# Reordering a graph-attention kernel: chunk-end sums, the split of e, the divisor, the tail's projections and one load

## The chip, the cores and the metric

The kernel runs on one core of one Trainium2 chip. The metric is the device time of one execution in microseconds (us). The kernel before takes 243.14 us in the median of three runs (242.45 to 243.92). Nothing else runs on the chip.

## The reference

One layer of a gated graph network over 2048 nodes with 256 features. The adjacency matrix is 2048 x 2048, holds zeros and ones, and serves both branches:

```python
type_sum = adj @ x                       # both branches use the same adj
attn_a = sigmoid(concat([type_sum, x], 1) @ Wa.T + ba)
attn_b = sigmoid(concat([type_sum, x], 1) @ Wb.T + bb)
h = x @ W_sa
scores = (h @ a_sa[0, :256])[:, None] + (h @ a_sa[0, 256:])[None, :]
e = where(adj != 0, exp(-leaky_relu(scores, 0.01)), 0)
x_a = (e / (sum(e, 1) + 1e-5)) @ h
x_b = adj @ (x @ W_gcnb) + b_gcnb
out = layernorm(x + sigmoid(attn_a * x_a + attn_b * x_b))
```

## The kernel before

**Tiling.** The rows of the output are cut into 4 chunks of 512. For each chunk the kernel runs over 16 tiles of 128 source nodes, so there are 64 units, worked on as 32 pairs; 8 pairs (`CPAIRS`) make a chunk. For each unit TensorE transposes a 512 x 128 piece of adj (`transpose_adj`, into `tp_bank`), ScalarE copies it as fp32r (`copy_adj`, into `a_t`) and a second time scaled (`scale_adj`, into `aq_t`), VectorE makes the edge weights from it (`edge_weights`, into `e_t`), ScalarE rounds a pair of those to their high part (`high_e`, into `e_hi`) and VectorE subtracts to get the low part (`low_e`, into `e_lo`). TensorE then sums over nodes: `sum_adj` adds x (high and low part) times adj into the banks `acc[A0]` and `acc[A1]`; `sum_e_high` and `sum_e_low` add x times e into `acc[E0]` and `acc[E1]`.

**End of a chunk.** The four sums leave PSUM as a high and a low part: `high_sums` on ScalarE (`t_hi`), `low_sums` on VectorE (`t_lo`). The next chunk's first `sum_adj` waits until `t_lo` of the A banks is made, and its first `sum_e_high` until `t_lo` of the E banks is. Each of the chunk's 4 blocks of 128 rows is then projected by `project(c, b, TO_G)` (W_gcnb and the gate vectors) and `project(c, b, TO_H)` (W_sa), in the gaps between pairs of the next chunk, at its pairs 0, 2, 4 and 5 (`PROJECT_AT`).

**The divisor.** The row sums of e are made by DMA: GpSimd's queue adds each pair of `e_t` into one of two halves of `den_parts` (`add_to_den`). `join_den` on VectorE joins them into `den_sum`, `denominators` on TensorE sums that over partitions, and `over_den` takes u / (sum + 1e-5). GpSimd may overwrite `den_parts` for the next chunk only after `join_den`.

**After the projection.** `gate_sums` (VectorE) makes z, `gates` (ScalarE) the sigmoid and the gated half, `scale_attn` and `mix_block` (VectorE) the mix, `squash` (ScalarE) its sigmoid, `residual` (GpSimd) adds x, `statistics` (VectorE), `deviation` (GpSimd), `shift_of` (VectorE) and `normalise` (ScalarE) are the layer norm, and SyncE's queue stores the block. The last chunk's four blocks have nothing to hide behind: they are the tail.

**Order.** Each engine has a program of its own, written out by hand as a loop over k = 0 to 31, and the engines meet at semaphores. An engine executes its instructions strictly in the order written. A "pass k" of TensorE is: `sum_adj` of pair k+1, transposes of pair k+2, `sum_e_high` and `sum_e_low` of pair k, and perhaps a projection. The engines ScalarE and VectorE handle pair k in their iteration k. Buffers: `a_t` 6 units, `aq_t` 4 units, e 3 pairs, raw adj 5 pieces.

**Loads.** SyncE's queue loads W_sa, then x and adj pieces in turn; the vector a_sa (broadcast to all partitions, `a_bc`) is loaded from ScalarE's queue. VectorE needs W_sa and a_bc for its first work (`vecs`), from which the scores follow.

## Time and profile before

| | |
|---|---|
| median of three runs | 243.14 us (242.45 to 243.92) |
| the profiled execution's own time | 243.98 us |
| its span, first to last instruction | 242.2 us |
| mean granted TensorE clock | 0.948 |
| busy (page, part 1): PE, DVE, ACT, POOL | 209.8, 162.0, 144.5, 48.9 us |

PE is TensorE's matmuls, PEld its weight loads, DVE is VectorE, ACT is ScalarE, POOL is GpSimd, SP is SyncE. The profile is one execution; the 1.8 us between its span and its own time lie around the instructions. A row of a timeline gives the start (us from the span's start), the length of a group of like instructions, the engine, the line of the kernel, output <- inputs, and in brackets how long the engine sat idle before it and what ended that.

### The profile page before, as it was taken

To read this page: it belongs to the slowest core of one execution; us is meant where nothing else is said; L and a number is where in the kernel's file an instruction comes from. 1 tells how busy PE (TensorE), PEld (TensorE's weight loads), DVE (VectorE), ACT (ScalarE), POOL (GpSimd) and SP (SyncE) were. 2 spreads that over 40 slices of the span, in tenths; PEclk is the share of its full clock that TensorE was granted. 3 is DMA by queue.
4 is the path that set the end of the run, shared out by engine and by line. 5 is a ranking of instruction groups with operands and counts; after the bars stand their busy time and mean duration, and the time that the engine had idled before them with its cause. 6 is when DMAs were issued, how large, how long until landed. Compare 5 with 4: busy or idle time off the path is not lost.

```text
span 242.2 us, 3523 instructions
## 1 busy us (share of the span) xinstructions
PE 209.8 (87%) x1172; PEld 170.8 (71%) x1172; DVE 162.0 (67%) x399; ACT 144.5 (60%) x262; POOL 48.9 (20%) x76
## 2 busy tenths in 40 slices
PE   5287998998959999997949999998959999998770
PEld 5265786876748888885738888885738888887570
DVE  0679979768593677767586686766465565678562
ACT  2189578666771748467706748477706758584524
POOL 3010111120011222220132222220031222222043
PEclk9779999999979999999979999999989999999975
DMA  4999999885535729695523949662024426272002
GB/s 144 384 330 379 379 295 284 249 210 147 173 156 108 217 43 223 148 248 120 195 85 114 266 86 204 164 141 57 22 87 141 89 56 139 56 156 65 22 0 87
DMA packets 19441, 39.15 MB, mean 162 GB/s; under 512 B 2016, under 2 KB 7008, under 8 KB 19424
## 3 DMA queue, kind: packets, MB, share of 16 engines
q0 software_dynamic: 4608, 16.78, 32.7%
q1 hardware_dynamic: 14672, 21.89, 25.7%
q10 hardware_dynamic: 144, 0.26, 0.5%
q8 instruction: 9, 0.15, 0.2%
q14 instruction: 8, 0.07, 0.1%
HBM read 20.06 MB, written 2.10 MB: 91 GB/s over the span
## 4 chain that ended last, share of the span: by engine, by line
issue 34%; PE 19%; DVE 17%; ACT 14%; POOL 10%; DMA 4%; POOLq 0%; DVEq 0%; ACTq 0%
PE acc L319 5%; PE acc L333 4%; ACT a_t L445 4%; ACT aq_t L453 4%; POOL den_parts L809 3%; DVE e_t L605 3%; PE acc L341 3%; DMA w_raw<-in_L_gnn_W_sa_dram 3%; POOL rstd L801 3%; POOL y L797 3%; ACT e_hi L460 2%; DVE early L588 2%; DVE t_lo L630 2%; DVE e_lo L613 2%; DMA den_parts<-e_t 2%
## 5 line engine op out<-in xcount | busy, mean ns | idle before, releaser
L333 PE MATMUL acc<-e_hi,x_parts 128*128 128x512 f32 x256 | 70.3, 419 | 8.8 <-DVE t_lo L630 8.8
L605 DVE SCALAR_TENSOR_TENSOR e_t<-w_row,p_col,aq_t 128x512 f32<-128x512 f32 x64 | 45.3, 748 | 40.9 <-ACT aq_t L453 37.6
L319 PE MATMUL acc<-a_t,x_parts 128*128 128x512 f32 x256 | 65.2, 397 | 4.2 <-DVE t_lo L630 3.4
L333 PEld LDWEIGHTS acc<-e_hi,x_parts 128*128 128x128 f32 x256 | 47.5, 196 | 18.7 <-issue 9.2
L319 PEld LDWEIGHTS acc<-a_t,x_parts 128*128 128x128 f32 x256 | 46.9, 190 | 15.4 <-issue 5.6
L445 ACT ACTIVATE a_t<-tp_bank 128x512 fp32r<-128x512 bf16 x64 | 34.6, 593 | 22.6 <-PE tp_bank L306 22.4
L613 DVE TENSOR_TENSOR e_lo<-e_t,e_hi 128x1024 fp32r<-128x1024 f32 x32 | 39.6, 1237 | 3.5 <-ACT e_hi L460 1.3
L453 ACT ACTIVATE aq_t<-tp_bank,q_col 128x512 f32<-128x512 bf16 x64 | 40.7, 697 | 0.1
L341 PE MATMUL acc<-e_lo,x_parts 128*128 128x512 f32 x128 | 36.2, 406 | 2.5 <-DVE e_lo L613 2.5
L809 POOL DMA_DIRECT2D den_parts<-e_t x24 | 20.9, 870 | 79.8 <-DVE e_t L605 77.4
L460 ACT ACTIVATE e_hi<-e_t 128x1024 fp32r<-128x1024 f32 x32 | 34.6, 1080 | 0.0
L341 PEld LDWEIGHTS acc<-e_lo,x_parts 128*128 128x128 f32 x128 | 25.2, 200 | 9.3 <-DVE e_lo L613 3.6
L497 ACT ACTIVATE attn<-z 128x2 f32<-128x2 f32 x16 | 3.2, 202 | 33.2 <-DVE z L681 33.1
L361 PE MATMUL post_bank<-w_parts,t_hi 128*128 128x256 f32 (+1 forms) x104 | 20.9, 293 | 1.7 <-DVE t_lo L630 1.7
L306 PEld LDWEIGHTS tp_bank<-ident_b,raw 128*128 128x128 bf16 x256 | 15.3, 102 | 8.0 <-issue 8.0
L306 PE MATMUL tp_bank<-ident_b,raw 128*128 128x128 bf16 x256 | 20.6, 226 | 0.0
L801 POOL TENSOR_TENSOR rstd<-var_eps,minus_half 128x1 f32<-128x1 f32 x16 | 9.6, 602 | 47.9 <-DVE var_eps L705 47.9
L361 PEld LDWEIGHTS post_bank<-w_parts,t_hi 128*128 128x128 f32 x104 | 17.3, 197 | 2.8 <-issue 2.1
L512 ACT ACTIVATE y_out<-y,shift,rstd 128x256 f32<-128x256 f32 x12 | 7.2, 596 | 19.1 <-DVE shift L710 19.1
L361 PE MATMUL post_bank<-w_parts,t_lo 128*128 128x256 f32 (+1 forms) x52 | 15.1, 291 | 0.0
L657 DVE CUSTOM_DVE_ANT_0 gate_products<-x_sb,gate_rows 128x256 f32<-128x256 f32 x32 | 15.0, 505 | 0.0
L815 POOL DMA_DIRECT2D den_parts<-e_t x8 | 4.9, 610 | 48.2 <-DVE den_sum L624 30.0
(84 smaller groups left out, 185.4 us busy)
## 6 DMA issues: line engine op xcount, KB each, us to landing
raw<-in_adj_dram SPq DMA_DIRECT2D x16, 1024.0 KB, 8.6
den_parts<-e_t POOLq DMA_DIRECT2D x32, 512.0 KB, 5.0
x_sb<-in_x_dram SPq DMA_DIRECT2D x4, 512.0 KB, 10.1
out_dram<-y_out SPq DMA_DIRECT2D x12, 128.0 KB, 3.6
out_dram<-raw SPq DMA_DIRECT2D x4, 128.0 KB, 1.7
early<-in_L_gnn_a_sa_dram ACTq DMA_DIRECT2D x1, 256.0 KB, 5.8
w_raw<-in_L_gnn_W_sa_dram SPq DMA_DIRECT2D x1, 256.0 KB, 6.4
w_raw<-in_L_gnn_W_gcnb_dram SPq DMA_DIRECT2D x1, 256.0 KB, 12.1
```

What stands on the lines that cost most here:

```text
L306: mm = nc.tensor.transpose(adj_t(2 * k + i)[:, b * P:(b + 1) * P], tops[:, b, at * P:(at + 1) * P], ident_b[:, :])
L319: mm = nc.tensor.matmul(acc[A0 + h][:, :], x_parts[:, part, t, h * P:(h + 1) * P], a_t[:, u % A_SLOTS, :], start=(t == 0 and part == HI), ...
L333: nc.tensor.matmul(acc[E0 + h][:, :], x_parts[:, part, t, h * P:(h + 1) * P], e_hi[:, k % E_PAIRS, i, :], start=(t == 0 and part == HI), s ...
L341: mm = nc.tensor.matmul(acc[E0 + h][:, :], x_parts[:, HI, t, h * P:(h + 1) * P], e_lo[:, k % E_PAIRS, i, :], start=False, stop=(t == T - 1))
L361: mm = nc.tensor.matmul(bank_[:, 0:width], of_t[:, first + k, rows], w_parts[:, of_w, to, k, 0:width], start=(k == 0 and of_t is t_hi and ...
L445: nc.scalar.activation(a_t[:, u % A_SLOTS, :], adj_t(u), ACT.Copy).then_inc(a_ready, 1)
L453: nc.scalar.activation(aq_t[:, u % AQ_SLOTS, :], adj_t(u), ACT.Copy, scale=q_col[:, u % T:u % T + 1]).then_inc(aq_ready, 1)
L460: nc.scalar.activation(e_hi[:, k % E_PAIRS, :, :].rearrange("p i m -> p (i m)"), e_t[:, k % E_PAIRS, :, :].rearrange("p i m -> p (i m)"), ...
L605: nc.vector.scalar_tensor_tensor(out=e_t[:, k % E_PAIRS, i, :], in0=w_row[:, c, :], scalar=p_col[:, u % T:u % T + 1], in1=aq_t[:, u % AQ_S ...
L613: nc.vector.tensor_tensor(e_lo[:, k % E_PAIRS, :, :], e_t[:, k % E_PAIRS, :, :], e_hi[:, k % E_PAIRS, :, :].bitcast(F32), ALU.subtract).th ...
L801: nc.gpsimd.tensor_tensor(rstd[:, q, :], var_eps[:, q, :], minus_half[:, :], ALU.pow).then_inc(rstd_ready, 1)
L809: pool.dma_start(den_parts[:, i, :, :].rearrange("p i m -> p (i m)"), e_t[:, k % E_PAIRS, :, :].rearrange("p i m -> p (i m)"), accum_op=AL ...
```

## The change

- **Sums first.** At the first iteration of a new chunk ScalarE makes `t_hi` of the A banks, and VectorE `t_lo`, ahead of the copies and edge weights of that pair; before they came after them. For the E banks (second iteration) they now follow the scaled copies and edge weights at once, ahead of the rounding of e and of `join_den`. `high_sums` starts on the first bank as soon as that bank's half is summed (`a0_summed`, `e0_summed`), and `sum_e_high` runs bank by bank, so it needs the second bank's `t_lo` four matmuls later.
- **e's high part in its own pair.** `high_e(k)` and `low_e(k)` stand in iteration k; before, in iteration k+1.
- **Divisor joined later.** `join_den` comes after `low_e`, and TensorE's `denominators` after the projection to G.
- **Tail.** Only blocks 0 and 1 of the last chunk are projected to G before `sum_e_high(31)`; blocks 2 and 3 after `sum_e_low(31)`. The last sigmoid (`squash` of block 3) comes before the first `normalise`.
- **Loads and start.** a_bc goes from ScalarE's queue to SyncE's, between W_sa and x. Eight more dummy transposes stand after `spread_vecs`.
- **Smaller moves.** `normalise` after the scaled copies, GpSimd's `residual` ahead of `deviation` and of the divisor's DMA, `gate_dots` one iteration earlier, `high_w` and `low_w` after the split of e.

The core of the diff:

```diff
             sp.dma_start(w_raw[:, TO_H, :, 0:d], w_sa.rearrange("(k p) n -> p k n", p=P)).then_inc(w_sa_loaded, 16)
+            sp.dma_start(a_bc[:, :], a_sa[0, :].partition_broadcast(P)).then_inc(a_loaded, 16)
...
             def sum_e_high(k):
-                for i in range(2):
-                    t = (2 * k + i) % T
-                    for h in range(KH):
-                        if t == 0 and c:
-                            pe.wait_ge(t_lo_ready, 4 * (c - 1) + 3 + h)
+                for h in range(KH):
+                    if k % CPAIRS == 0 and c:
+                        pe.wait_ge(t_lo_ready, 4 * (c - 1) + 3 + h)
+                    for i in range(2):
+                        t = (2 * k + i) % T
...
             spread_vecs()
+            for _ in range(WARM_UP // 2):
+                nc.tensor.transpose(acc[E1][:, 0:P], ident_f[:, :], ident_f[:, :])
...
+                    project(pc, pb, TO_G)
                     if pb == 0:
                         denominators(pc)
-                    pe.wait_ge(t_lo_ready, 4 * pc + 2)
-                    project(pc, pb, TO_G)
...
-            for b in range(BLOCKS):
+            for b in range(2):
                 project(LAST, b, TO_G)
             sum_e_high(PAIRS - 1)
...
             sum_e_low(PAIRS - 1)
+            for b in range(2, BLOCKS):
+                project(LAST, b, TO_G)
```

ScalarE's loop in the new version (VectorE's has the same shape: mix, `low_sums` A, edge weights, `low_sums` E, statistics, `gate_dots`, `low_e`, `join_den`, shift, z):

```python
                mixed = blocks_at(k - AHEAD - 1)
                if mixed is not None:
                    gates(*mixed)
                if c and at == 0:
                    high_sums(c - 1, A0)
                copy_adj(k)
                scale_adj(k)
                if c and at == 1:
                    high_sums(c - 1, E0)
                # then normalise, squash, loads' high parts, and last
                high_e(k)
```

**ScalarE at the first chunk's end**, before (iterations 8 and 9, as issued; `x2` is two in a row):

```order
L445 ACTIVATE a_t<-tp_bank0 128x512 [waits a_used,adjT_in_psum]
L445 ACTIVATE a_t<-tp_bank0 128x512 [waits a_used]
L453 ACTIVATE aq_t<-tp_bank0,q_col 128x512 [waits e_ready] x2
L486 ACTIVATE t_hi<-acc0 128x512 [waits right_dots_ready,a_used,left_dots_ready,bias_ready]
L486 ACTIVATE t_hi<-acc1 128x512
L460 ACTIVATE e_hi<-e_t 128x1024 [waits e_used,e_ready]
L460 ACTIVATE e_hi<-e_t 128x1024 [waits e_used,e_ready]
L486 ACTIVATE t_hi<-acc2 128x512 [waits e_used]
L486 ACTIVATE t_hi<-acc3 128x512
```

and now (the last row of iteration 7, iteration 8, and the end of 9):

```order
L464 ACTIVATE e_hi<-e_t 128x1024 [waits e_used,e_ready]
L493 ACTIVATE t_hi<-acc0 128x512 [waits right_dots_ready,a0_summed,left_dots_ready,bias_ready]
L493 ACTIVATE t_hi<-acc1 128x512 [waits a_used]
L449 ACTIVATE a_t<-tp_bank0 128x512 [waits a_used,adjT_in_psum]
L449 ACTIVATE a_t<-tp_bank0 128x512 [waits a_used]
L457 ACTIVATE aq_t<-tp_bank0,q_col 128x512 [waits e_ready] x2
L457 ACTIVATE aq_t<-tp_bank1,q_col 128x512 [waits e_ready] x2
L493 ACTIVATE t_hi<-acc2 128x512 [waits e0_summed]
L493 ACTIVATE t_hi<-acc3 128x512 [waits e_used]
L464 ACTIVATE e_hi<-e_t 128x1024 [waits e_used,e_ready]
```

`e_hi` of pair 7 has moved ahead of the chunk's end, both `t_hi` of the A banks ahead of the copies of pair 8, and those of the E banks ahead of the `e_hi` beside them.

**VectorE, second iteration of the chunk**, before:

```order
L605 SCALAR_TENSOR_TENSOR e_t<-w_row,p_col,aq_t 128x512 [waits den_added0,e_hi_ready,aq_ready] x2
L613 TENSOR_TENSOR e_lo<-e_t,e_hi 128x1024 [waits e_used,e_hi_ready]
L619 TENSOR_TENSOR den_parts<-den_parts 128x1024 [waits den_added1,den_added0]
L624 TENSOR_TENSOR den_sum<-den_parts 128x512 [waits den_pairs_ready]
L630 TENSOR_TENSOR t_lo<-acc2,t_hi 128x512 [waits t_hi_ready]
L630 TENSOR_TENSOR t_lo<-acc3,t_hi 128x512 [waits t_hi_ready]
```

and now (between the third and the fourth row stand the gate vectors' products, left out here):

```order
L606 SCALAR_TENSOR_TENSOR e_t<-w_row,p_col,aq_t 128x512 [waits den_added0,e_hi_ready,aq_ready] x2
L631 TENSOR_TENSOR t_lo<-acc2,t_hi 128x512 [waits t_hi_ready]
L631 TENSOR_TENSOR t_lo<-acc3,t_hi 128x512 [waits t_hi_ready]
L614 TENSOR_TENSOR e_lo<-e_t,e_hi 128x1024 [waits e_used,e_hi_ready]
L620 TENSOR_TENSOR den_parts<-den_parts 128x1024 [waits den_added1,den_added0]
L625 TENSOR_TENSOR den_sum<-den_parts 128x512 [waits den_pairs_ready]
```

`t_lo` of the E banks has moved from behind the low part of e and the join to right behind the edge weights.

**TensorE in the tail**, before (the last matmul of each projection to G, and the first of the sums over `e_hi`, of the divisor and of the sums over `e_lo`):

```order
L365 MATMUL tp_bank0<-bias_rows,bias_pick 128x258
L365 MATMUL tp_bank1<-bias_rows,bias_pick 128x258
L365 MATMUL acc0<-bias_rows,bias_pick 128x258
L365 MATMUL acc1<-bias_rows,bias_pick 128x258
L333 MATMUL acc2<-e_hi,x_parts 128x512 [waits e_hi_ready]
L350 MATMUL post_bank0<-ones_f,den_sum 128x1 [waits den_sum_ready,z_ready,gated_ready]
L341 MATMUL acc2<-e_lo,x_parts 128x512 [waits e_lo_ready]
```

and now:

```order
L369 MATMUL tp_bank0<-bias_rows,bias_pick 128x258
L369 MATMUL tp_bank1<-bias_rows,bias_pick 128x258
L337 MATMUL acc2<-e_hi,x_parts 128x512 [waits e_hi_ready]
L354 MATMUL post_bank0<-ones_f,den_sum 128x1 [waits den_sum_ready,z_ready,gated_ready]
L345 MATMUL acc2<-e_lo,x_parts 128x512 [waits e_lo_ready]
L369 MATMUL acc0<-bias_rows,bias_pick 128x258
L369 MATMUL acc1<-bias_rows,bias_pick 128x258
```

Two projections to G have moved behind the last sum over `e_lo`.

## Rows read from the trace of the kernel before

**Rows 1.** PE's waits: line <- releaser: total us, times, longest us.

```profile
PE acc L333 <- DVE t_lo L630: 8.8, 3, 3.1
PE acc L319 <- DVE t_lo L630: 3.4, 3, 1.5
...
PE acc L341 <- DVE e_lo L613: 2.5, 2, 1.7
```

**Rows 2.** Timeline, first chunk's end: start, us, instruction [idle before <- releaser].

```profile
65.27 1.11 ACT L486 ACTIVATE t_hi<-acc 128x512 fp32r<-128x512 f32 x2
...
66.58 1.22 DVE L619 TENSOR_TENSOR den_parts<-den_parts 128x1024 f32<-128x1024 f32 x1
...
67.83 0.69 DVE L624 TENSOR_TENSOR den_sum<-den_parts 128x512 f32<-128x512 f32 x1
68.44 1.28 DVE L630 TENSOR_TENSOR t_lo<-acc,t_hi 128x512 fp32r<-128x512 f32 x2
...
69.27 3.27 PE L333 MATMUL acc<-e_hi,x_parts 128*128 128x512 f32 x8 [2.59 <-DVE t_lo L630]
```

**Rows 3.** Windows: stretch, length, busy PE, PEld, DVE, ACT, POOL, granted clock, DMA share, GB/s.

```profile
70.00:73.41 3.41, 3.41 (x9) 2.62 (x9) 3.41 (x10) 1.21 (x1) 1.02 (x2) 0.50 0.78 308
...
179.20:182.60 3.40, 3.40 (x9) 2.63 (x9) 0.92 (x4) 1.20 (x3) 1.59 (x3) 0.50 0.47 192
```

**Rows 4.** Timeline of a full pass in the second chunk.

```profile
76.22 2.02 PE L319 MATMUL acc<-a_t,x_parts 128*128 128x512 f32 x8
...
76.92 0.48 ACT L501 ACTIVATE mix<-post_bank,attn 128x256 f32<-128x256 f32 x1
...
78.50 2.09 PE L333 MATMUL acc<-e_hi,x_parts 128*128 128x512 f32 x8
...
78.73 1.09 ACT L445 ACTIVATE a_t<-tp_bank 128x512 fp32r<-128x512 bf16 x2 [1.34 <-PE tp_bank L306]
79.70 1.27 ACT L453 ACTIVATE aq_t<-tp_bank,q_col 128x512 f32<-128x512 bf16 x2
...
80.43 1.41 DVE L605 SCALAR_TENSOR_TENSOR e_t<-w_row,p_col,aq_t 128x512 f32<-128x512 f32 x2 [2.10 <-ACT aq_t L453]
...
80.84 1.08 ACT L460 ACTIVATE e_hi<-e_t 128x1024 fp32r<-128x1024 f32 x1
...
81.35 0.84 PE L319 MATMUL acc<-a_t,x_parts 128*128 128x512 f32 x3
...
81.95 1.23 DVE L613 TENSOR_TENSOR e_lo<-e_t,e_hi 128x1024 fp32r<-128x1024 f32 x1
```

**Rows 5.** Timeline of the start.

```profile
7.19 0.43 DVE L576 CUSTOM_DVE_ANT_0 e_t<-w_raw,early 128x256 f32<-128x256 f32 x1 [7.19 <-DMA w_raw<-in_L_gnn_W_sa_dram]
...
11.59 1.11 PE L291 MATMUL post_bank<-ident_f,s_clip 128*128 128x128 f32 x4 [1.75 <-DVE s_clip L594]
...
17.74 2.08 PE L319 MATMUL acc<-a_t,x_parts 128*128 128x512 f32 x8 [0.83 <-ACT a_t L445]
...
24.07 1.19 PE L341 MATMUL acc<-e_lo,x_parts 128*128 128x512 f32 x4 [1.73 <-DVE e_lo L613]
```

**Rows 6.** Issues of loads: KB each, us from issue to landing.

```profile
early<-in_L_gnn_a_sa_dram ACTq DMA_DIRECT2D x1, 256.0 KB, 5.8
```

**Rows 7.** Timeline of the tail.

```profile
215.97 1.06 POOL L797 TENSOR_TENSOR y<-x_sb,mix 128x256 f32<-128x256 f32 x1
...
216.46 1.66 DVE L613 TENSOR_TENSOR e_lo<-e_t,e_hi 128x1024 fp32r<-128x1024 f32 x1
...
221.12 0.47 PE L361 MATMUL tp_bank<-w_parts,t_hi 128*128 128x258 f32 x2 [0.75 <-DVE t_lo L630]
...
230.06 0.47 PE L361 MATMUL post_bank<-w_parts,t_hi 128*128 128x256 f32 x2 [1.69 <-DVE t_lo L630]
...
231.53 0.48 DVE L695 SCALAR_TENSOR_TENSOR raw<-post_bank,alpha,raw 128x256 f32<-128x256 f32 x1 [1.61 <-PE post_bank L361]
...
236.46 0.40 ACT L506 ACTIVATE raw<-raw 128x256 f32<-128x256 f32 x1
```

154 lines of the change are left out of this document (77 added, 77 removed).

## Prediction

> **What bounds the kernel now.** I read PE's waits first, since PE is busy for 209.8 of 242.2 us and the other engines for 162 or less. Nearly all that PE waits for after the start is one thing: `t_lo`, the low part of a finished chunk's sums [rows 1]. The E banks cost 8.8 us in three waits (one per chunk end that is followed by another chunk), the A banks 3.4 in three. Then I read the timeline around one of the E waits for what is late [rows 2]. ScalarE's `t_hi` is done at 66.4, but VectorE first makes e's low part, then joins the divisor from 66.58 to 68.5, and only then makes `t_lo`; PE gets it 2.59 us late. Third, the clock. Behind each of the three E waits stands a stretch of 3.4 us in which the granted clock is 0.50, the lower level of 1.2 GHz, though PE is busy all through; PE had done little in the 3 us ahead of it [rows 3]. Half of 3.4 us, 1.7, is lost in each, 5.1 in all; the eight matmuls over `e_hi` alone take 3.27 us there [rows 2] against 2.09 in a full pass [rows 4]. Last, a full pass [rows 4]: sums of adj and transposes 2.28 us (76.22 to 78.50), sums of e 2.85, together 5.13. That is a floor that the change leaves alone. So what can be won in the middle is 8.8 + 3.4 + 5.1 = 17.3 us, and some at either end.
>
> **What the reordering does to a chunk end.** I lay it out from S, the start of the pass that sums the chunk's last pair over adj, with durations from [rows 2, 4]: copies 1.09, scaled copies 1.27, edge weights 1.41 (0.7 of it after the last scaled copy), `e_hi` 1.08, `e_lo` 1.23, `t_hi` 1.11 and `t_lo` 1.28 for two banks, join 1.22 + 0.69, gates of a block 0.7 (0.2 + 0.48).
> - A banks: summed at S+1.85. ScalarE is through with block 3's gates at about S+2.35, `t_hi` ends at 3.45, `t_lo` at 3.6 and 4.2. PE wants it at S+5.13. The wait goes (before, copies and scaled copies, 2.35 us, stood ahead of it). The copies of the next pair come 1.1 later, at S+4.0 for the first; they too are wanted at 5.13.
> - E banks: summed at S+10.26. ScalarE has copied and scaled the pair by S+9.95 and makes `t_hi` until 11.1 to 11.4, VectorE ends the edge weights at 10.8 and `t_lo` at 11.5 and 12.1. PE wants the first at 10.26 + 2.28 = 12.55 and the second four matmuls later. The wait of about 3 us goes, and with it what precedes the low clock.
> - Divisor: now statistics, gate products, `e_lo` and then the join: it ends at S+16.95. PE wants it behind the E sums (S+15.4) and seven matmuls of the projection to G; twelve matmuls of 512 columns take 2.85, so one of 256 takes about 0.12 and G 0.84: S+16.25. A new wait of 0.7. In the third chunk end there are no gate products any more (16 blocks are through), and it is nil.
> - GpSimd's `deviation` of block 3 is queued behind the divisor's DMA, which waits for the join; VectorE's shift waits for it (about 1.2 us), and behind that stand the next edge weights, `e_hi`, `e_lo`, z, and on ScalarE the gates and then the copies for pair 3 of the chunk. I get them 0.7 and 0.55 us late at the second and third chunk end; at the first there is no such block, and none.
> - At the first chunk end ScalarE and VectorE still run late from the start: 0.5 us of wait for A, 0.45 for E, 1.0 for the divisor.
>
> New waits: 0.5 + 0.45 + 1.0 + 0.7 + 0.7 + 0.55, about 4.0 us, none as long as the 2.6 that precede a low clock; the A waits of up to 1.5 us before had none behind them. These are the least certain numbers: from below 0 (all hidden), from above 8 (each twice). I take 4.0.
>
> **e's high part in its own iteration.** ScalarE now waits in each iteration for the edge weights of the same pair: 1.09 + 1.27 + 0.7 + 1.08 + hand-over 0.1 = 4.25 us, with gates 4.95; normalise and squash fit into the 0.7 of waiting or come in passes with a projection, which last 1.5 longer. Below 5.13 in both. Cost nothing, with 0.2 to 0.9 us of cover; in return e is ready a pass earlier. VectorE: 1.41 + 1.23 and at most 2.7 of gate products, statistics and mix, most of which fits into the 1.1 us for which it waits for `e_hi`. One row speaks of a price: `e_lo` took 1.66 us instead of 1.23 beside a `residual` on GpSimd, from 215.97 [rows 7]; the twelve residuals that now come earlier can meet an edge weight instead, 12 x 0.43 = 5.2 us of VectorE at most, under cover. The Trainium skill, SBUF — State Buffer, section on who interferes with whom, says that a VectorE instruction with two SBUF inputs and a GpSimd one that reads SBUF exclude each other for a whole instruction; the row shows a part of one only, and by the rule the sum stays the same as long as the cover holds.
>
> **Start.** The low part of pair 0 is made before the edge weights of pair 1: the wait of 1.73 at 24.07 [rows 5] goes, and the second wait for `e_lo` of 0.8 (2.5 in all, [rows 1]) too. Against it: ScalarE's copies of pair 1 stand behind `e_hi` of pair 0, so that the wait of 0.83 at 17.74 [rows 5] grows by 0.5; those of pair 2 come 0.25 late; those of pair 6 stand behind two roundings of W and come 0.75 late. The eight extra transposes start at 9.8 and last about 2, into the 1.75 us for which PE sits idle; the next transposes, at 11.59 [rows 5], may come 0.2 later, but with PE busy the clock should be back sooner, 0.5 us on the first edge weights (0 if it is not). Net -2.5 + 1.5 - 0.5 = 1.5 us won.
>
> The load of a: W_sa ends VectorE's wait at 7.19 [rows 5], a lands 5.8 us after its issue at 0.7 [rows 6], so about 0.7 earlier. On one queue the two are still the first 512 KB; a goes out 0.5 us later, W_sa no longer shares with it. I take 0, between 1 lost and 1 won. The Trainium skill (Trainium Kernel Development and Optimization, Key Constraints) says that loads of all queues run on the same 16 DMA engines and interleave, a second queue saving issue time only; by that the move would cost the 0.5 us of one issue, which is within those bounds.
>
> **Tail.** Before, PE waits 0.75 for A and 1.69 for E's low parts at 230.06, and then projects at half clock [rows 7]. Now two projections to G, 2 x 0.84 = 1.7 us, lie in the second gap instead of ahead of it: 1.7. A's wait shrinks to 0.3: 0.45. The first mix comes 1.47 us after the projections start (231.53 against 230.06); at full clock the projection takes 0.85, but the mix now stands behind the sigmoid of block 3's gates: 0.3 less. The last squash, at 236.46 [rows 7] behind a normalise of 0.6, moves ahead of it: 0.5 at the end of the chain. Together 2.9 us (1.5 to 3.5).
>
> **Sum.** 17.3 - 4.0 + 1.5 + 2.9 = 17.7 us. The profiled execution took 243.98, so 226.3; its time lies 0.8 above the median of the runs, so I say 226.0, which is 7% less.
>
> **Rivals.**
> - The clock falls anyway. The new waits gather (divisor, then shift) in one stretch at each chunk end, and PE is idle long enough there that the clock goes to 0.50 as now. For it: two or three waits within 10 us. Against: it fell before only behind more than 2.5 us of idleness in one piece. Price 5.1 us at most, 231.
> - The divisor takes the place of `t_lo`. If `join_den` ends 3 us later than I lay it out (VectorE late by a few small waits, each of which holds up all behind it), PE waits 3 us more at three chunk ends and has the low clock too: 9 + 5.1, 240. For it: it now stands behind statistics, gate products and `e_lo`. Against: 17 us lie between the chunk's last sums over adj and its use.
> - Slower. The round trip ScalarE, VectorE, ScalarE within one iteration becomes the bound. It decides from the point where the cycle is longer than PE's 5.13. If normalise and squash (0.6 + 0.44) don't fit into the wait, it is 6.0 in passes with gates; were all 24 passes of the later chunks so, 24 x 0.9 = 21.6 is lost and it takes 247.6. Against: passes with a projection last 6.7, and two in three have no gates.
> - Nothing changes: E's low part is as late as before because `t_hi` is. It would need ScalarE 2.5 us later than VectorE at 66.4 [rows 2]; the time stays at 243. Little speaks for it.
>
> **How the numbers follow.** My sum 0.72, with a range of its own from 223.5 (no new waits) to 229.5 (double waits); the clock 0.12, 229 to 233; the divisor 0.10, 233 to 241; slower 0.03; nothing 0.03. The range from 223.5 to 232 leaves out the divisor case, the two last ones and a little at the lower end. About 0.5% (1.2 us) is what a measurement of this kernel can tell from no change; faster than that 0.94, within 0.03, slower 0.03.
>
> **What would show it.** PE's waits for `t_lo` should fall from 12.2 us to about 1, with new ones for the divisor (under 2 us) and for `a_t` (about 2). The granted clock should have no 0.50 stretch between 16 us and the tail. The passes stay at 5.13. `e_lo` is ready a pass ahead. In the tail the projections to H follow at 0.12 us each with no gap. I am wrong if PE waits for `e_hi`, `e_lo` or `a_t` in ordinary passes, or if the start is longer than now.

## The result, and the profile after

The changed kernel takes **222.09 us** (median of 4 runs, 222.02 to 222.48) against 242.79 for the kernel before beside it: a ratio of 0.9145 [0.9109, 0.9182], 20.7 us or 8.5% less. The forecast was 226.0 with a range from 223.5 to 232.0: right in its direction and in the place of the gain, but 3.9 us too high, and the time lies 1.4 us under the range.

Only the ten executions of experiment 1 spread widely (238.15 to 244.37 us): its time and ratio are those of the five within 1.5% of the fastest, while its profile is of one of the longer ones (242.0).

First TensorE's waits (columns as in [rows 1]; the changed file's lines are a few numbers further down):

```profile
PE acc L321 <- ACT a_t L449: 3.5, 3, 2.0
PE post_bank L378 <- POOL ident_b L792: 1.9, 1, 1.9
PE post_bank L283 <- DVE vecs L577: 1.8, 1, 1.8
PE acc L321 <- DVE x_parts L637: 0.8, 1, 0.8
```

No wait for `t_lo` is left of the 12.2 us in [rows 1], none for it in the tail, and none for `e_lo`. What is left in the body are two waits for `a_t`, 0.93 us at 122.85 and 0.61 at 171.77; the third, of 1.99, is at the start. The timeline of the first chunk's end, in place of [rows 2]:

```profile
60.49 1.09 ACT L493 ACTIVATE t_hi<-acc 128x512 fp32r<-128x512 f32 x2
...
61.16 1.28 DVE L631 TENSOR_TENSOR t_lo<-acc,t_hi 128x512 fp32r<-128x512 f32 x2
...
62.99 2.07 PE L337 MATMUL acc<-e_hi,x_parts 128*128 128x512 f32 x8
...
64.18 1.22 DVE L620 TENSOR_TENSOR den_parts<-den_parts 128x1024 f32<-128x1024 f32 x1
65.43 0.69 DVE L625 TENSOR_TENSOR den_sum<-den_parts 128x512 f32<-128x512 f32 x1
...
66.65 0.95 PE L354 MATMUL post_bank<-ones_f,den_sum 128*128 128x1 f32 x8
```

`t_lo` is through at 62.44, before TensorE comes to the E banks at 62.99; the eight matmuls take 2.07 us and not 3.27; the divisor is joined behind `t_lo`, ends at 66.12 and is wanted at 66.65. The second chunk's end has the chain of which the prediction spoke, over GpSimd:

```profile
104.11 1.13 POOL L807 TENSOR_TENSOR y<-x_sb,mix 128x256 f32<-128x256 f32 x1 [4.93 <-ACT mix L507]
...
111.20 1.09 ACT L449 ACTIVATE a_t<-tp_bank 128x512 fp32r<-128x512 bf16 x2
...
114.93 1.05 PE L354 MATMUL post_bank<-ones_f,den_sum 128*128 128x1 f32 x8
...
115.45 0.62 POOL L825 DMA_DIRECT2D den_parts<-e_t  x1 [9.32 <-DVE den_sum L625]
...
116.64 1.99 PE L321 MATMUL acc<-a_t,x_parts 128*128 128x512 f32 x8
116.71 0.16 DVE L713 SCALAR_TENSOR_TENSOR shift<-mean_var,rstd 128x1 f32<-128x1 f32 x1 [1.83 <-POOL rstd L811]
...
116.90 0.60 ACT L513 ACTIVATE y_out<-y,shift,rstd 128x256 f32<-128x256 f32 x1 [3.46 <-DVE shift L713]
...
121.40 0.16 DVE L684 TENSOR_TENSOR z<-post_bank,gate_x 128x2 f32<-128x2 f32 x1
...
122.85 2.11 PE L321 MATMUL acc<-a_t,x_parts 128*128 128x512 f32 x8 [0.93 <-ACT a_t L449]
```

The residual of block 3 (`y`) runs at 104.11, long before GpSimd's DMA of the divisor, which waits for the join for 9.32 us. The shift comes at 116.71, VectorE having waited 1.83 us for it, but ScalarE had copied `a_t` at 111.20, ahead of the normalise that waits 3.46 us for the shift. Only the next pair's gates, for which `z` comes at 121.40, make TensorE wait.

The granted clock by stretch (columns as in [rows 3]):

```profile
6.83:17.77 10.94, 7.58 (x44) 6.23 (x45) 8.58 (x33) 7.51 (x13) 0.75 (x1) 1.00 0.89 314
17.77:21.18 3.41, 3.41 (x15) 2.59 (x14) 3.38 (x9) 1.26 (x3) 0.27 (x1) 0.50 1.06 400
21.18:215.74 194.56, 189.21 (x1108) 156.09 (x1106) 146.52 (x350) 135.55 (x244) 46.12 (x62) 1.00 0.64 167
```

All three stretches at 1.2 GHz behind the chunk ends are gone; from 21.18 us until TensorE has finished the clock is at 2.4 GHz. One stretch of 3.41 us at 0.50 stands in the start, behind the wait of 1.99:

```profile
5.81 0.43 DVE L577 CUSTOM_DVE_ANT_0 e_t<-w_raw,early 128x256 f32<-128x256 f32 x1 [5.81 <-DMA early<-in_L_gnn_a_sa_dram]
...
12.90 2.08 PE L321 MATMUL acc<-a_t,x_parts 128*128 128x512 f32 x8 [0.81 <-DVE x_parts L637]
16.98 3.08 PE L321 MATMUL acc<-a_t,x_parts 128*128 128x512 f32 x8 [1.99 <-ACT a_t L449]
```

VectorE begins at 5.81 and not at 7.19 [rows 5], and now it is a that lands last. In the tail the second gap of [rows 7] is filled:

```profile
203.53 2.01 PE L337 MATMUL acc<-e_hi,x_parts 128*128 128x512 f32 x8
205.38 0.95 PE L354 MATMUL post_bank<-ones_f,den_sum 128*128 128x1 f32 x8
206.19 1.17 PE L345 MATMUL acc<-e_lo,x_parts 128*128 128x512 f32 x4
...
207.72 1.29 DVE L631 TENSOR_TENSOR t_lo<-acc,t_hi 128x512 fp32r<-128x512 f32 x2 [0.21 <-ACT t_hi L493]
```

To compare kernels I cut the span at the starts of TensorE's passes over adj in the timeline (32 passes, one for each pair of tiles): the start reaches to the eighth pass, a chunk's end from its last pass to the third pass of the next chunk (for chunk 1) or from its last pass to the fourth (chunks 2 and 3), the tail from the last pass to the end of the span:

| us | start | end of chunk 1 | chunk 2 | chunk 3 | tail | span |
|---|---|---|---|---|---|---|
| before | 52.57 | 23.65 | 29.71 | 29.26 | 26.57 | 242.2 |
| changed | 50.12 | 18.14 | 24.36 | 23.65 | 23.19 | 220.2 |
| gain | 2.45 | 5.51 | 5.35 | 5.61 | 3.38 | 22.0 |

The stretches in between take 30.24, 25.10 and 25.10 us before and 30.23, 25.27 and 25.24 after, 0.3 more in all. The gain of the start is the least certain: nine profiles (the changed kernel's and those of experiments 1 to 4, 7, 8, 10 and 16) run the same program up to there, and their starts take 48.44 to 50.49 us.

### The profile page after: what moved, and what is told of

Same layout as the page of the kernel before. It is cut to its first block, busy times and chain, and to the rows that moved or that the text cites. A ratio compares the mean times of both kernels' runs of the same rounds, so it can differ in the third digit from the quotient of the medians.

```text
span 220.2 us, 3528 instructions
## 1 busy us (share of the span) xinstructions
PE 203.9 (93%) x1180; PEld 168.2 (76%) x1180; DVE 160.5 (73%) x399; ACT 147.4 (67%) x262; POOL 50.1 (23%) x76
## 4 chain that ended last, share of the span: by engine, by line
PE 74%; DVE 9%; ACT 6%; issue 5%; DMA 2%; POOL 2%; POOLq 0%; SPq 0%; DVEq 0%
PE acc L321 23%; PE acc L337 22%; PE acc L345 11%; PE post_bank L365 7%; PE tp_bank L308 6%; ACT a_t L449 2%; DVE e_t L606 2%; DMA early<-in_L_gnn_a_sa_dram 2%; ACT e_hi L464 1%; DVE t_lo L631 1%; DVE den_parts L620 1%; PE post_bank L293 1%; POOL rstd L811 1%; POOL raw L807 1%; ACT aq_t L457 1%
## 5 line engine op out<-in xcount | busy, mean ns | idle before, releaser
L337 PE MATMUL acc<-e_hi,x_parts 128*128 128x512 f32 x256 | 66.8, 403 | 0.0
L337 PEld LDWEIGHTS acc<-e_hi,x_parts 128*128 128x128 f32 x256 | 46.0, 190 | 8.2
L464 ACT ACTIVATE e_hi<-e_t 128x1024 fp32r<-128x1024 f32 x32 | 33.9, 1061 | 20.8 <-DVE e_t L606 20.1
L614 DVE TENSOR_TENSOR e_lo<-e_t,e_hi 128x1024 fp32r<-128x1024 f32 x32 | 39.1, 1222 | 9.4 <-ACT e_hi L464 9.4
L345 PE MATMUL acc<-e_lo,x_parts 128*128 128x512 f32 x128 | 34.5, 391 | 0.0
L345 PEld LDWEIGHTS acc<-e_lo,x_parts 128*128 128x128 f32 x128 | 24.0, 188 | 5.4
L807 POOL TENSOR_TENSOR y<-x_sb,mix 128x256 f32<-128x256 f32 x12 | 11.2, 930 | 50.7 <-ACT mix L507 50.7
L365 PE MATMUL post_bank<-w_parts,t_hi 128*128 128x256 f32 (+1 forms) x104 | 20.1, 285 | 0.1
L365 PEld LDWEIGHTS post_bank<-w_parts,t_hi 128*128 128x128 f32 x104 | 16.8, 189 | 1.2 <-issue 0.3
L365 PE MATMUL post_bank<-w_parts,t_lo 128*128 128x256 f32 (+1 forms) x52 | 14.6, 281 | 0.0
```

Source lines behind the costliest of these rows:

```text
L337: nc.tensor.matmul(acc[E0 + h][:, :], x_parts[:, part, t, h * P:(h + 1) * P], e_hi[:, k % E_PAIRS, i, :], start=(t == 0 and part == HI), s ...
L345: mm = nc.tensor.matmul(acc[E0 + h][:, :], x_parts[:, HI, t, h * P:(h + 1) * P], e_lo[:, k % E_PAIRS, i, :], start=False, stop=(t == T - 1))
L365: mm = nc.tensor.matmul(bank_[:, 0:width], of_t[:, first + k, rows], w_parts[:, of_w, to, k, 0:width], start=(k == 0 and of_t is t_hi and ...
L464: nc.scalar.activation(e_hi[:, k % E_PAIRS, :, :].rearrange("p i m -> p (i m)"), e_t[:, k % E_PAIRS, :, :].rearrange("p i m -> p (i m)"), ...
L614: nc.vector.tensor_tensor(e_lo[:, k % E_PAIRS, :, :], e_t[:, k % E_PAIRS, :, :], e_hi[:, k % E_PAIRS, :, :].bitcast(F32), ALU.subtract).th ...
```

## The experiments

All times are medians, with the ratio to the kernel before that ran on the same chip (the experiments ran on four chips, and the kernel before takes 242.64 to 243.31 us on them); the changed kernel stands at 0.9145 [0.9109, 0.9182]. "Changed, but" is the changed kernel with the edit shown.

**1. Sums put back, both (ratio 0.9886 [0.9839, 0.9932], 241.03 us).**

```diff
-                if c and at == 0:
-                    high_sums(c - 1, A0)
...
+                if c and at == 0:
+                    high_sums(c - 1, A0)
                 high_e(k)
+                if c and at == 1:
+                    high_sums(c - 1, E0)
```

> The changed kernel with the evacuation of the sums at the ends of the first three chunks put back where it stood, behind the copies of the pair (A0, A1: ScalarE behind aq_t, VectorE behind the gate's dots and in front of e's low part; E0, E1: ScalarE behind e's high part, VectorE behind the divisor's join); everything else is as in the changed kernel. Theory (this move alone is worth what the waits for t_lo cost): the waits for t_lo come back, 12.2 us in six places, and with each of the three E waits a window of half clock (1.7 us each): 12 to 18 us longer, 234 to 240. Rival (the clock and the waits went by the other edits, e's high part in its own pair above all): under 4 us longer.

18.9 us slower than the changed kernel by the medians, 18.0 by the ratios: at the upper end of the theory's 12 to 18 or just above it. TensorE's waits:

```profile
PE acc L337 <- DVE t_lo L631: 9.2, 3, 3.1
PE acc L321 <- DVE t_lo L631: 6.8, 3, 2.6
```

VectorE's halves stand late in the same way. The rival (it was the other edits) falls. The edit does not give back the order before to the letter. The A waits are 6.8 us (2.31, 2.57 and 1.88) and not 3.4 as in [rows 1], because VectorE now has work ahead of `t_lo` that stood behind it before: two gate products (0.42 each and their reads) at the first end, a block's statistics (three instructions, 0.7 us) and the gate products at the second, the statistics alone at the third. Up to 3.4 us of the price come from that.

**2. and 3. One of the two put back (E: 0.9581 [0.952, 0.9642], 232.36 us; A: 0.9509 [0.9464, 0.9554], 230.33 us).** The edits are the E half and the A half of the one above.

> The changed kernel with only the evacuation of E0 and E1 put back (ScalarE behind e's high part, VectorE behind the divisor's join). Theory by the terms of the sum: 8.8 us of waits and 5.1 us of half clock come back, less what the later join no longer costs: 10 to 14 us longer, 232 to 236. Rival (the half clock comes only from the A and the E wait together): 6 to 9 us longer, and no window at 0.50 behind the chunk ends.

> The changed kernel with only the evacuation of A0 and A1 put back (ScalarE behind the copies a_t and aq_t, VectorE behind the gate's dots). Theory by the terms of the sum: 3.4 us of waits come back and no half clock: 2.5 to 4.5 us longer, 224.6 to 226.6. Rival (the lead of 2 us that the changed kernel's copies have hides it): within 1 us of 222.1. Second rival (the longer wait brings a window of half clock at each chunk end): 5 to 9 us longer.

E cost 10.3 us, at the lower end of the theory: 9.3 us of waits (three, of 3.02, 3.23 and 3.02) and in the body only one stretch of low clock, behind the first. A cost 8.2, above the theory and within the second rival: 6.8 us of waits, with the same work ahead of `t_lo` as in experiment 1, and two stretches at the low level. One begins as the wait of 2.31 ends, one 1.5 us after that of 1.88, and none follows that of 2.57:

```profile
57.00:60.40 3.40, 3.35 (x8) 2.48 (x8) 1.64 (x2) 0.30 (x2) 0.00 (x0) 0.51 0.11 20
109.40:112.80 3.40, 3.40 (x20) 2.56 (x21) 1.62 (x3) 0.76 (x2) 0.00 (x0) 1.00 0.00 0
163.00:166.40 3.40, 3.40 (x15) 2.55 (x15) 0.00 (x0) 1.68 (x4) 0.00 (x0) 0.54 0.00 0
```

**4. Divisor joined ahead of t_lo (0.916 [0.9123, 0.9196], 222.07 us).**

```diff
                 if c and at == 1:
+                    join_den(c - 1)
                     low_sums(c - 1, E0)
...
-                if c and at == 1:
-                    join_den(c - 1)
```

> The changed kernel with the divisor's join ahead of VectorE's evacuation of E0 and E1, in place of behind e's low part. Theory (what stands ahead of t_lo on VectorE is on the path): the join takes 1.3 us and first waits for the last addition on the DMA queue; t_lo of E comes 1.3 to 2.5 us later at each of three chunk ends, of which some 0.7 to 1.8 us are slack, so 1 to 4 us longer in all. Rival (the slack in front of the sum with e's high part hides it): within 0.5 us of 222.1.

The median is the changed kernel's, as the rival says. But the profile has the waits for `t_lo` of the theory, 3.0 us in three (the longest 1.6), and the first chunk's end takes 20.11 us against 18.14. At the second the wait for `a_t` of 0.9 is gone in return (23.76 against 24.36); the third is as long as before (23.72 against 23.65). This leaves 1.4 us at the ends. The medians don't show it, and the spread of the starts is large enough to hide it, so the theory isn't refuted either: it is open whether the order of the join is worth its 1 us.

**5. Sums first, alone, in the kernel before (0.9752 [0.9704, 0.98], 237.01 us).** ScalarE's part; VectorE's and the two counters of the banks go with it.

```diff
+                if k >= CPAIRS and k % CPAIRS == 0:
+                    high_sums(k // CPAIRS - 1, A0)
                 copy_adj(k)
                 scale_adj(k)
+                if k >= CPAIRS and k % CPAIRS == 1:
+                    high_sums(k // CPAIRS - 1, E0)
```

> The kernel before with one edit alone: at the ends of the first three chunks the sums are evacuated first (A0, A1 by ScalarE ahead of the pair's copies and by VectorE ahead of the edge weights; E0, E1 right behind the pair's scaled copies and edge weights), each bank freed by itself. Theory (the terms of the sum: 12.2 us of waits and three windows of half clock, 5.1 us, less part of the 2 us of new waits): 15 to 17.3 us shorter than the kernel before, 225.5 to 228. Rival (without e's high part in its own pair the edges are too late, so TensorE waits for e_lo or t_lo anyway): 6 to 12 us shorter, with waits for e_lo at the chunk ends. Rival (clock falls all the same): 12 us shorter.

Only 6.3 us of the 15 to 17.3. The number is the first rival's (6 to 12), but the waits that it names, for `e_lo` or `t_lo` at the chunk ends, are not there. There are new ones: in the body 4.9 us for `a_t` (0.81, 2.12 and 2.00; the fourth below, 1.04, is in the start), 1.7 for `e_hi` and 0.6 for the divisor. This is how the long one comes about at the second end:

```profile
PE acc L320 <- ACT a_t L448: 6.0, 4, 2.1
```

```profile
120.06 0.62 POOL L822 DMA_DIRECT2D den_parts<-e_t  x1 [8.58 <-DVE den_sum L630]
120.70 0.75 POOL L804 TENSOR_TENSOR y<-x_sb,mix 128x256 f32<-128x256 f32 x1
...
121.49 0.43 DVE L707 BATCH_NORM_STATS2 stats<-y 128x6 f32<-128x256 f32 x1 [1.99 <-POOL y L804]
...
122.40 0.68 POOL L808 TENSOR_TENSOR rstd<-var_eps,minus_half 128x1 f32<-128x1 f32 x1 [0.94 <-DVE var_eps L711]
...
123.11 0.16 DVE L716 SCALAR_TENSOR_TENSOR shift<-mean_var,rstd 128x1 f32<-128x1 f32 x1
...
123.31 0.60 ACT L518 ACTIVATE y_out<-y,shift,rstd 128x256 f32<-128x256 f32 x1 [6.95 <-DVE shift L716]
123.81 1.06 ACT L448 ACTIVATE a_t<-tp_bank 128x512 fp32r<-128x512 bf16 x2
...
124.44 3.59 PE L320 MATMUL acc<-a_t,x_parts 128*128 128x512 f32 x8 [2.12 <-ACT a_t L448]
```

Read from the top: GpSimd's DMA waits 8.58 us for the joined divisor, and behind it in program order stands the residual of block 3, whose input is long there. Its statistics, rstd and shift follow one another over two engines, ScalarE waits 6.95 us in a normalise whose result only goes to the output, and behind that stand the copies that TensorE needs. Half clock follows there too, as the eight matmuls in 3.59 us show.

**6. The two orders added to it (0.9328 [0.9291, 0.9365], 226.83 us).** To experiment 5: ScalarE normalises behind the copies, GpSimd adds the residual ahead of the divisor's DMA.

```diff
-                    normalise(at[0] * BLOCKS + at[1])
                 copy_adj(k)
                 scale_adj(k)
+                    normalise(at[0] * BLOCKS + at[1])
...
+                    residual(at[0] * BLOCKS + at[1])
                     deviation(at[0] * BLOCKS + at[1])
                 add_to_den(k)
-                    residual(at[0] * BLOCKS + at[1])
```

> The kernel before with the sums evacuated first, as in the run with that edit alone, and two orders of the changed kernel more: ScalarE normalises a block behind the pair's copies and not ahead of them, and GpSimd takes a block's residual sum ahead of the divisor's DMA and not behind it. The run with the sums alone showed a new wait for a_t of 2.12 us at 124.44: the residual of block 3 stood behind a divisor DMA that waits for the join (8.58 us), then statistics, rstd, shift, normalise and only then the copies. Theory (that chain is what ate the gain at the second and third chunk end, some 4.5 us each with the half clock it brings): 7 to 10 us below the run with the sums alone, 227 to 230. Rival (what is missing is e's high part in its own pair): within 2 us of 237.

10.2 us less: the theory holds, a little beyond its range, and the rival (e's high part) falls, as does that of experiment 5. In the body no wait of TensorE is left but 0.5 us for the divisor:

```profile
PE post_bank L353 <- DVE den_sum L630: 0.5, 3, 0.2
```

**7. and 8. Each order taken back in the changed kernel (normalise ahead: 0.9435 [0.9391, 0.9479], 229.58 us; residual behind: 0.9661 [0.9622, 0.97], 234.91 us).** The first is one half of the edit above in reverse. The second is not only the other half: VectorE's statistics of a block move too, from ahead of the gate products to behind the join, since otherwise GpSimd and VectorE would wait for each other.

> The changed kernel with one order taken back: ScalarE normalises a block ahead of the pair's copies. It then waits for the shift of block 3 (116.71 and 116.87) before the copies that now start at 111.20, so TensorE finds no a_t at 116.64. Theory: a wait of 1.5 to 2.1 us at the second and third chunk end, more behind it, and with the 0.5 to 1.7 us of half clock: 3 to 8 us longer, 225 to 230. Rival (the order on ScalarE alone does nothing, since GpSimd's order already makes the shift early): within 1 us of 222.1.

> The changed kernel with the other order taken back: GpSimd adds a block's residual behind the divisor's DMA, and VectorE takes the statistics behind the join (without which the two would wait for each other). The residual of block 3 then waits for the join (115.45) in place of running at 104.11; statistics, rstd and shift of it come near 119. Theory (ScalarE's copies no longer stand behind the normalise, so only VectorE's shift holds up the next edge weights, 2.5 us later than now): 2 to 6 us longer. Rival (hidden by the pass of lead): within 1 us of 222.1.

7.5 us for the first, near the top of what was expected. 12.8 us for the second, twice the theory's upper end: it also spoils the tail (27.21 us against 23.19, with a wait of 2.84 for `t_lo` and a stretch of low clock), which was not thought of. Each alone brings back waits for `a_t` at the second and third end, of 1.23 us each in experiment 7 (with 1.08 and 0.45 for the divisor ahead of them) and of 2.62 and 2.53 in experiment 8:

```profile
117.77 0.62 POOL L825 DMA_DIRECT2D den_parts<-e_t  x1 [7.00 <-DVE den_sum L625]
118.41 0.75 POOL L807 TENSOR_TENSOR y<-x_sb,mix 128x256 f32<-128x256 f32 x1
...
126.84 2.83 PE L321 MATMUL acc<-a_t,x_parts 128*128 128x512 f32 x8 [2.62 <-ACT a_t L449]
```

Experiment 8 has a second effect, which its expectation leaves out. In nine of the twelve blocks of the body GpSimd's residual now begins 0.25 us ahead of VectorE's `e_lo`, and `e_lo` takes 1.89 to 1.93 us in place of 1.22; the first of them:

```profile
75.79 1.08 POOL L807 TENSOR_TENSOR y<-x_sb,mix 128x256 f32<-128x256 f32 x1
...
76.04 1.93 DVE L614 TENSOR_TENSOR e_lo<-e_t,e_hi 128x1024 fp32r<-128x1024 f32 x1 [0.44 <-ACT e_hi L464]
```

That is 6 us more of VectorE. No run separates it, or the moved statistics, from the order on GpSimd, so that 12.8 us is the price of all three together.

The chunk ends of experiments 1 and 5 to 8, cut as above:

| us | chunk 1 | chunk 2 | chunk 3 |
|---|---|---|---|
| before: neither | 23.65 | 29.71 | 29.26 |
| sums first alone (5) | 18.78 | 29.51 | 28.14 |
| all other edits, sums late (1) | 26.70 | 30.74 | 29.81 |
| sums first, both orders (6) | 18.79 | 23.45 | 23.39 |
| changed, normalise ahead (7) | 18.83 | 29.49 | 27.44 |
| changed, residual behind (8) | 18.18 | 28.00 | 27.01 |
| changed | 18.14 | 24.36 | 23.65 |

At the first chunk end no block waits to be normalised, and the sums alone bring 4.9 us of the 5.5. At the other two the sums alone bring 0.2 and 1.1, and both together 5.4 and 5.6 (6.3 and 5.9 in experiment 6, which has no wait for `a_t` there). The rest alone (row 1) brings nothing: these ends are 1.0 and 0.6 longer than before, which is what the A waits grew by there (1.0 and 0.7) through VectorE's order in that experiment. The two waits lie one behind the other in the same stretch: TensorE stood for `t_lo`, and with that gone it would stand for the residual's chain.

**9. e's high and low part one pair later again (0.9178 [0.914, 0.9216], 222.95 us).**

```diff
-                high_e(k)
+                if k:
+                    high_e(k - 1)
...
-                low_e(k)
+                if k:
+                    low_e(k - 1)
```

> The changed kernel with e's high and low part one pair later on ScalarE and VectorE, as in the kernel before; everything else is as in the changed kernel. Theory (own pair is worth the two waits for e_lo of the start, 2.5 us, less what it costs there, so 1.0 to 1.5 us net, and nothing in the body): 0.5 to 1.5 us longer, 222.6 to 223.6. Rival (it is what lets the evacuated sums come early, as E's high part no longer stands between): 4 us and more longer, with waits at the chunk ends. Rival (the start is paced by VectorE alone): within 0.5 us.

0.9 us more, within the theory's 0.5 to 1.5, but the intervals overlap, so that it isn't told from nothing. In the profile the waits for `e_lo` of 2.5 us are back at the start, which takes 51.08 us against 50.12; the ends of chunks 2 and 3 are 0.5 and 0.6 shorter (23.82, 23.05), with 0.40 of the wait for `a_t` left at the second and none at the third, but the stretches behind them are 0.6 and 0.3 longer, with waits for `e_hi` of 0.32 and 0.23. The rival that this edit carries the change falls.

**10. The tail's gate projections all ahead again (0.9187 [0.9143, 0.9231], 222.80 us).**

```diff
-            for b in range(2):
+            for b in range(BLOCKS):
                 project(LAST, b, TO_G)
...
-            for b in range(2, BLOCKS):
-                project(LAST, b, TO_G)
```

> The changed kernel with the gate projections of all four blocks of the last chunk again ahead of the last pair's sum with e's high part, and none in the gap ahead of the H projections; the order on ScalarE and VectorE stays as changed. Theory (the two projections in the gap are worth their own 1.7 us, which here come back as a wait for t_lo of the last chunk, with half clock behind it): 1.5 to 2.5 us longer, 223.6 to 224.6. Rival (with the gate values of all four blocks early the chain of mixes starts sooner and makes up for it): within 0.5 us of 222.1.

```profile
PE post_bank L365 <- DVE t_lo L629: 1.7, 1, 1.7
```

The wait for `t_lo` is back at its 1.7 us, with a stretch of low clock behind it (210.4 to 213.6), and the tail takes 25.11 us against 23.19, 1.9 more in this profile. The median is only 0.7 higher, under the theory's 1.5, and the intervals overlap. The profiled start happened to have no stretch of low clock (48.44 us against 50.12), which hides 1.7 of it in that execution; whether the starts explain the other three is not known. So the gap is worth 1.7 to 1.9 by the profile and 0.7 by the medians.

**11. a's load on ScalarE's queue again (0.9194 [0.9164, 0.9224], 223.39 us), and 12. its move alone in the kernel before (0.9976 [0.9949, 1.0004], 242.41 us).** Shown is the edit of 11; that of 12 is its reverse.

```diff
-            sp.dma_start(a_bc[:, :], a_sa[0, :].partition_broadcast(P)).then_inc(a_loaded, 16)
+            act.dma_start(a_bc[:, :], a_sa[0, :].partition_broadcast(P)).then_inc(a_loaded, 16)
```

> The changed kernel with one edit taken back: the 256 KB load of a is issued on ScalarE's queue again, beside the loads of W_sa and x, and no longer on SyncE's queue ahead of x. Theory (the gain of 2.45 us at the start is for more than half the load: on its own queue it shares the 16 DMA engines with W_sa and delays it, so the first VectorE operation starts at 7.19 in place of 5.81): vecs again at about 7.2, the first sum at about 14.3 in place of 12.9, and the time 1.0 to 1.5 us longer, 223.1 to 223.6. Rival (the second queue only saves issue time, 0.5 us, which this edit gives back as a gain): 221.6. Rival (nothing, the start has room): 222.1.

> The kernel before with one edit: the load of a is issued on SyncE's queue behind W_sa's and ahead of x's, and not on ScalarE's queue. Theory (on one queue W_sa and a land in turn, and neither is slowed by the other; the same edit taken back in the changed kernel cost 1.3 us): the first VectorE operation starts near 5.8 to 6.3 in place of 7.19, and the time is 0.7 to 1.4 us shorter. Rival (the 1.4 us that the changed kernel's profile showed is mostly the spread of landings from one execution to the next, which its other profiles put at 7.3 to 8.5 for the transposes behind it): within 0.5 us. Rival (a second queue only saves issue time): 0.5 us longer.

The two loads in the changed kernel and before, by what the profile has of DMA issues (KB each, us from issue to landing):

```profile
w_raw<-in_L_gnn_W_sa_dram SPq DMA_DIRECT2D x1, 256.0 KB, 2.7
early<-in_L_gnn_a_sa_dram SPq DMA_DIRECT2D x1, 256.0 KB, 4.4
```

```profile
w_raw<-in_L_gnn_W_sa_dram SPq DMA_DIRECT2D x1, 256.0 KB, 6.4
```

On one queue W_sa is there 2.7 us after its issue and a 4.4; on two queues W_sa takes 6.4 and a the 5.8 of [rows 6]. When VectorE begins can be read in all 18 profiles. With the load on ScalarE's queue (4 kernels) at 6.88 to 7.29 us, ended each time by W_sa; with it on SyncE's (14 kernels) at 5.77 to 6.96, median 6.03, ended by a. So VectorE begins 1.1 us earlier, and the 1.4 of the two profiles compared above is that and some luck. In the time the move is worth 1.3 us by experiment 11, as its theory said, and 0.6 (-0.1 to 1.2) by the ratio of experiment 12, under the theory's 0.7 and next to its first rival (within 0.5). The rival that a second queue saves time has the wrong sign in both, but neither experiment alone is told from nothing.

**13. Without the eight extra transposes (0.9148 [0.9118, 0.9177], 221.98 us).**

```diff
-            for _ in range(WARM_UP // 2):
-                nc.tensor.transpose(acc[E1][:, 0:P], ident_f[:, :], ident_f[:, :])
```

> The changed kernel without the 8 extra transposes ahead of s_left. Theory: they hold the granted clock at 1.00 until 17.8 us, as the trace shows; without them it falls to 0.50 somewhere between 8 and 15 us as in the kernel before, and the transposes of adj and the first sum (2.1 us at full clock, twice that at half) run at half speed: 0.5 to 1.5 us longer, about 223.0. Rival (the first two sums wait for ScalarE's a_t copies anyway, 0.8 and 1.99 us of waiting, so slower matmuls fill waits): within 0.3 us of 222.1. Second rival: without the work ahead the clock's fall from 17.8 to 21.2 us moves to an earlier stretch where TensorE waits, and the time is 0.5 to 1 us shorter.

The same. Its profile has no stretch of low clock at all before the tail, that of the changed kernel one. The theory that the transposes hold the clock and win time by it falls.

**14. Pair 1's copies ahead at the start (0.9196 [0.9168, 0.9223], 223.41 us).**

```diff
-                copy_adj(k)
+                if k != 1:
+                    copy_adj(k)
...
                 scale_adj(k)
+                if k == 0:
+                    copy_adj(1)
```

> The changed kernel with ScalarE's copies a_t of pair 1 ahead of the copy of x's second group and e's high part of pair 0 (both 1.06 us). The copies then end near 15.1 and not 17.2, so TensorE's wait of 1.99 us at 16.98 shrinks to near 0.3, and x's second group and e's high part come 1.9 us later, where ScalarE has 2.15 us idle behind them. Theory (the wait itself costs 1.7 us and brings the window of half clock from 17.77 to 21.18, another 1.7 us): 1.5 to 3 us shorter, 219 to 220.6. Rival (TensorE then waits for e's high part, or for the second group of x, in place of a_t, since the start is bound by ScalarE and VectorE and not by the order): within 0.5 us of 222.1.

A miss: 1.3 us longer by the medians (the intervals overlap), not 1.5 to 3 shorter. The 1.99 us at 16.98 are gone and come back as

```profile
23.05 3.47 PE L321 MATMUL acc<-a_t,x_parts 128*128 128x512 f32 x8 [1.79 <-ACT a_t L449]
```

with the low clock behind it, and 0.8 us for `e_lo`. That fits the rival, a start paced by ScalarE and VectorE in which the order chooses only where TensorE waits; that it is longer and not the same is left open.

**15. The same, and copies ahead of the gates (0.9106 [0.9076, 0.9135], 221.07 us), and 16. copies ahead of the gates alone (0.9035 [0.9, 0.9069], 219.40 us).**

```diff
-                if mixed is not None:
+                if mixed is not None and at != 3:
                     gates(*mixed)
...
                 copy_adj(k)
+                if mixed is not None and at == 3:
+                    gates(*mixed)
```

> As the run with a_t's copies of pair 1 ahead, and also at each chunk's fourth pair ScalarE copies a_t before it takes the gates of the first block (which wait for z until 121.40 and 121.60). Theory: the waits of 0.93 us at 122.85 and 0.61 us at 171.77, and its like in the first chunk's end if any, go: 1.2 to 1.5 us shorter than the run with the first edit alone. Rival (the gates come 2.4 us later, so the mix and the H projections of that block and the next wait): as long as the run with the first edit alone or up to 1 us longer.

> The changed kernel with one edit: at each chunk's fourth pair ScalarE copies a_t before it takes the gates of the first block. Theory (the waits of 0.93 and 0.61 us for a_t in the second and third chunk end are on the path; the run with this edit and another was 2.3 us below the run with the other alone): 1.2 to 2.3 us shorter than the changed kernel, 219.8 to 220.9. Rival (the gates come 2.4 us later and turn into another wait): 221.6 to 222.6.

Experiment 15 is 2.3 us below experiment 14, more than the 1.2 to 1.5 expected. In experiment 16 both waits for `a_t` in the body go (chunk ends 18.14, 23.26 and 22.87 us), and the gates that come later make no new one. It gained 2.7 us, somewhat more than the 1.2 to 2.3 expected (its profile accounts for 1.9), and is the fastest of all: **9.7% below the kernel before, 1.2% below the changed one**, the intervals apart.

```profile
PE acc L321 <- ACT a_t L449: 2.8, 2, 2.1
PE post_bank L378 <- POOL ident_b L794: 1.9, 1, 1.9
PE post_bank L283 <- DVE vecs L579: 1.8, 1, 1.8
```

## Why the prediction was right in its mechanism, and which step failed

**In short.** The mechanism held: what was waited for, and where the gain is. The step that failed is a term of the sum, the new waits: 4.0 us were laid out and 1.5 measured. The lower end of the range fell with it, and by a slip of its own: it was to stand for no new waits, but was not worked out from the sum.

**What bounds the kernel: right.** Of 22.0 us of span 16.5 came from the three chunk ends, where 17.3 were said to be had.

**The layout of a chunk end: right where sized, but credited to the wrong edit.** `t_hi` and `t_lo` came before they were wanted. The prediction laid out the changed program as a whole, and that layout held. But its text puts the 17.3 us down to the earlier evacuation alone. Experiments 5 to 8 show that at two of the three ends that is only the first of two obstacles; alone in the kernel before it is worth 6.3 us of time. It did see that GpSimd's `deviation` stands behind the divisor's DMA. It did not see that in the kernel before the residual stands there too, with statistics behind it, and that the change takes it out.

**New waits, 4.0 us: mis-sized, the largest error.** The terms for `a_t`, 0.7 and 0.55, measured 0.93 and 0.61. But the three of the first chunk end (0.5 + 0.45 + 1.0) measured nothing (up to 0.3 for the divisor in other profiles), where ScalarE and VectorE had been taken to be late from the start, and the divisor's 0.7 at the second came to 0.1 at most: the join ended at 114.88, 16.4 behind the pass's start where 16.95 was laid out, and the seven matmuls to G took 1.14 us (113.79 to 114.93), not 0.84. The ends gained 16.5 us where 13.3 were said: 3.2 of the 4.3 us by which the span fell further (22.0) than the sum had it (17.7). The new waits, 1.5 in place of 4.0, are 2.5 of that; the other 0.7 is in no term and stays open. Start and tail have 0.95 and 0.5 of the 4.3, and the stretches in between give 0.3 back.

**Start, 1.5 won: measured 2.45.** The load of a was taken as 0 between 1 lost and 1 won and was worth 1.1 us of VectorE's begin, at the far end of its bounds (0.6 and 1.3 in the time). The rule of the Trainium skill that was weighed there (Trainium Kernel Development and Optimization, Key Constraints: queues share the DMA engines, a second one saves issue time only) would have made it 0.5 lost. The runs disagree with that sum, though the edit also sends x's load off 0.5 us later and so does not change the number of queues alone: VectorE begins at 7.1 us with two queues (mean of four) and at 6.0 with one (median of fourteen). The wait at pair 1 grew by 1.16, not 0.5 (1.99 against 0.83). The gain of 0.5 through the extra transposes wasn't there (experiment 13). And the expectation that no low clock would stand behind 16 us failed: 17.77 to 21.18 was one. The size itself is one draw: nine profiles have the new start at 48.44 to 50.49 us, and three the old one at 51.90 to 52.68 (before and experiments 5 and 6), which puts the gain between 1.4 and 4.2.

**Tail, 2.9 won: measured 3.38**, inside its 1.5 to 3.5. The term of the gap, 1.7, measured 1.9 by the profile of experiment 10, but 0.7 by its medians.

**e's high part at no cost: right** for the passes (the 25.1 us between chunk ends are the same). VectorE's `e_lo` took 1.21 to 1.23 us in all 32, so that none met a residual of GpSimd. Five gate products did and took 0.96 in place of 0.42, but five did before as well (0.97). The price that was weighed there is real where the two meet: experiment 8 has 0.67 us on each of nine `e_lo`.

**The rivals.** The clock did not fall at the chunk ends, as the larger part of the chances had it, but the reason given ("behind more than 2.5 us in one piece") is no rule: see below. The divisor did not take the place of `t_lo`; no experiment delays the join by the 3 us that this rival needs (experiment 4 moves it forward), so that its price stays untested. The round trip between ScalarE and VectorE did not become the bound.

**The range and the middle** have two slips of arithmetic. "No new waits" leaves 226.0 - 4.0 = 222.0 by the prediction's own sum, and not 223.5; "double waits" gives 230.0, not 229.5. With 222.0 the measured 222.09 would have lain just inside, and with the load at +1 as well the bounds give 221.0. And 226.3 holds for the profiled execution: taking off the 0.8 by which that one lies above the median gives 225.5, not 226.0, so that 0.5 of the 3.9 us is this slip.

## What to carry to other kernels

Where engines work in program order, an evacuation of finished sums belongs first in the pass in which its result is wanted, and nothing whose result only leaves the chip (a normalise, a store) ahead of what the bound engine waits for. When one wait is taken away, follow each queue on to the next instruction that waits there: two obstacles in the same stretch can each look nearly worthless when removed alone (0.2 and 1.1 us, and nothing) and be worth the whole together (5.4 and 5.6). Where a sum has several small uncertain losses, ask what cover each has in the lead that the other edits bring, and carry all the bounds into the range.
